# Layer 2 of each chunk moved behind its own layer 1, with one layer 0 in between

**Trace summary.** How to read it: one execution, slowest core, us unless ns; L and a number is a source line. 1 busy time by engine, 2 the same in 40 slices (tenths; PEclk the granted TensorE clock), 3 DMA queues, 4 the chain that set the end, 5 groups by cost and what they waited for, 6 DMA issues and landing times.

```text
span 661.9 us, 6362 instructions
## 1 busy us (share of the span) xinstructions
PE 607.4 (92%) x2022; PEld 381.7 (58%) x2022; DVE 545.1 (82%) x511; ACT 345.3 (52%) x397; POOL 532.3 (80%) x323
## 2 busy tenths in 40 slices
PE   0259688999999999999999999999999999999998
PEld 0026355655666666666666666666666666666643
DVE  2255749889899999999999999998999989899920
ACT  4032527455564656474656556464747465565412
POOL 6747577979999999999999999999899976576620
PEclk9978897999999999999999999999999999999999
DMA  6689944939494766859394949587695949290200
GB/s 228 163 200 276 253 129 113 273 111 281 132 294 138 246 200 184 260 144 295 103 284 117 284 125 291 147 242 202 180 265 145 277 111 266 108 290 5 68 1 0
DMA packets 58984, 122.96 MB, mean 186 GB/s; under 512 B 39243, under 2 KB 42315, under 8 KB 46582
## 3 DMA queue, kind: packets, MB, share of 16 engines
q1 hardware_dynamic: 52850, 117.63, 62.4%
q0 software_dynamic: 5120, 1.29, 1.6%
q10 hardware_dynamic: 980, 3.63, 1.5%
HBM read 120.58 MB, written 1.94 MB: 185 GB/s over the span
## 4 chain that ended last, share of the span: by engine, by line
PE 45%; POOL 22%; issue 13%; DMA 8%; SPq 6%; ACT 3%; DVE 2%; ACTq 0%; POOLq 0%
PE acc L745 42%; POOL z_lo L384 13%; POOL looked_up L372 10%; DMA pair_x<-x_scratch 4%; SPq L432 3%; DMA x_scratch<-looked_up 2%; SPq L459 2%; DMA looked_up<-in_table,rows_all 1%; ACT z_hi L561 1%; PE acc L814 1%; ACT hidden L539 1%; DVE z L666 1%; ACT direct L539 1%; DVE whole L666 1%; DVE z_lo L675 1%
## 5 line engine op out<-in xcount | busy, mean ns | idle before, releaser
L384 POOL TENSOR_TENSOR z_lo<-z,z_hi 128x1024 fp32r<-128x1024 f32 (+1 forms) x158 | 378.7, 2398 | 68.0 <-ACT z_hi L561 64.0
L745 PE MATMUL acc<-whole,w_whole 128*128 128x512 f32 (+1 forms) x542 | 251.9, 599 | 0.0
L561 ACT ACTIVATE z_hi<-z 128x1024 fp32r<-128x1024 f32 (+1 forms) x158 | 167.3, 1059 | 139.2 <-DVE z L666 94.5
L745 PE MATMUL acc<-z_hi,w_hi 128*128 128x512 f32 (+1 forms) x474 | 187.9, 478 | 13.7 <-ACT z_hi L561 13.7
L372 POOL DMA_INDIRECT looked_up<-in_table,rows_all x160 | 152.9, 956 | 29.7 <-issue 26.5
L666 DVE TENSOR_TENSOR whole<-field_x,hidden 128x1024 f32<-128x1024 f32 x128 | 154.9, 1211 | 11.6 <-PE acc L745 6.7
L666 DVE TENSOR_TENSOR z<-field_x,hidden 128x1024 f32<-128x1024 f32 x128 | 154.9, 1210 | 10.9 <-ACT hidden L539 10.9
L745 PEld LDWEIGHTS acc<-whole,w_whole 128*128 128x128 f32 (+1 forms) x542 | 103.8, 192 | 93.8 <-issue 85.4
L745 PE MATMUL acc<-z_lo,w_hi 128*128 128x512 f32 (+1 forms) x474 | 151.6, 401 | 6.4 <-POOL z_lo L384 4.5
L745 PE MATMUL acc<-z_hi,w_lo 128*128 128x512 f32 (+1 forms) x474 | 149.3, 397 | 0.0
L745 PEld LDWEIGHTS acc<-z_hi,w_hi 128*128 128x128 f32 (+1 forms) x474 | 90.2, 191 | 73.5 <-issue 48.3
(11 more groups left out here) (41 smaller groups left out, 78.3 us busy)
## 6 DMA issues: line engine op xcount, KB each, us to landing
field_x<-x_scratch SPq DMA_DIRECT2D x80, 512.0 KB, 5.1
field_x<-x_scratch SPq DMA_DIRECT2D x160, 256.0 KB, 6.0
pair_x<-x_scratch SPq DMA_DIRECT2D x16, 1170.0 KB
pair_x<-x_scratch SPq DMA_DIRECT2D x16, 468.0 KB
pair_x<-x_scratch SPq DMA_DIRECT2D x16, 234.0 KB
field_x<-in_w ACTq DMA_DIRECT2D x2, 1280.0 KB, 9.2
looked_up<-in_table,rows_all POOLq DMA_INDIRECT x160, 5.7
x_scratch<-looked_up SPq DMA_DIRECT2D x32, 40.0 KB
```

Of the source, the lines that this page charges most:

```text
L384: nc.gpsimd.tensor_tensor(z_lo[at, LO.slot(s, unit), 0:unit.n], z[at, Z.slot(s, unit), 0:unit.n], z_hi[at, HI.slot(s, unit), 0:unit.n].bit ...
L561: nc.scalar.activation(z_hi[at, slot, 0:unit.n], src, ACT.Copy).then_inc(hi_ready, 1)
L745: done = nc.tensor.matmul(dst, w[at, k], v[at, k], start=start and k == 0, stop=stop and k == unit.n - 1)
```

**Starting point.**

| what | before |
|---|---|
| time, median of 3 runs | 662.84 us (661.86 to 670.47) |
| the profiled execution: its own time, its span | 663.69 us, 661.9 us |
| PE busy in the span | 607.4 us (92%) |
| DVE, POOL, ACT busy | 545.1, 532.3, 345.3 us |
| PE busy from 0 to 140 us | 92.6 of 140 us |
| PE, DVE, POOL busy from 300 to 460 us | 159.54, 151.95, 151.07 of 160 us |
| ACT relu to `hidden`, 64x512, x64 | 649 ns each, two in a row for a layer |
| PE waited for ACT `z_hi` | 13.7 us in 5 waits, the longest 4.2 |
| PE waited for POOL `z_lo` | 4.5 us in 11 waits |

**Task.**

```
e = stack([tbl_f[ids[:, f]] for f in range(39)], axis=1)          # 512 x 39 x 16
h = e
for i, (W, b) in enumerate(zip(Ws, bs)):                          # 3 layers, 128 channels
    z = einsum('bfd,bgd->bfgd', e, h)
    cur = relu(einsum('bfgd,fgl->bld', z, W.reshape(39, Fk, 128)) + b[None, :, None])
    h, direct = (cur[:, :64], cur[:, 64:]) if i != 2 else (None, cur)
    outs.append(direct)
z = concatenate(outs, axis=1).sum(-1)                             # 512 x 256
h = relu(concatenate([z, dense_ctx], axis=1) @ W_top1 + b_top1)   # 272 -> 512
h = relu(h @ W_top2 + b_top2)                                     # 512 -> 256
y = h @ W_top3
```

**Change tried.** Layer 2 of chunk c is worked in step c, behind layer 1 of chunk c and layer 0 of chunk c+1. There are 16 steps; in the last there is no layer 0, and the rows of the top that take the dense inputs stand between layers 1 and 2. `hidden2` has one buffer in place of two, and layer 2 reads the `field_x` of the same chunk as layer 1. The loads of `field_x` are for two chunks ahead. The order in which GpSimd issues gathers, and the places in a step where accumulators are drained and components are summed, are new. At the start `field_x` of chunk 0 is loaded once `pair_x` of chunk 0 has landed.

```diff
-AHEAD_OF_STEP = {1: 0, 0: 1, 2: -1}
+AHEAD_OF_STEP = {1: 0, 0: 1, 2: 0}
...
-LAG = {1: 5, 0: 5, 2: 5}
+SUMS_OF_LAST = 3
+LAST_SUMS0 = 6
+DRAIN = {2: 4, 0: 2}
 AHEAD_GATHERS = 7
-CATCH_UP = 4
+GATHERS_AFTER = (1, 1, 1, 1, 1, 2, 0, 1, 1, 1)
...
-FIRST_PARTS = 3
+FIRST_PARTS = 2
...
         hidden1 = pb("hidden1", [P, COLS])
-        hidden2 = [pb(f"hidden2_{i}", [P, COLS]) for i in range(2)]
+        hidden2 = pb("hidden2", [P, COLS])
+        spare = pb("spare", [P, COLS])
         zp = pb("zp", [P, ZP_SLOTS, UNIT, COLS])
-        top1_acc = [zp[:, 0, 0], zp[:, 0, 1], hidden1[:], x_psum[:]]
-        top2_acc = [acc[0][:], acc[1][:]]
-        y_acc = hidden2[0][0:1]
+        top1_acc = [acc[LAST.u][:], hidden1[:], x_psum[:], spare[:]]
+        top2_acc = [zp[:, 0, 0], zp[:, 0, 1]]
+        y_acc = hidden2[0:1]
...
             for part in range(2):
                 load_pair_x(0, part)
+
+            sp.wait_ge(pair_x_loaded[1], PAIR_X_INC)
             for part in range(FIELD_PARTS):
                 load_field_x(0, 0, part)
                 if part == FIRST_PARTS - 1:
-                    store_x(BEFORE, 1, 1, 0)
+                    store_x(1)
...
-            def step(s):
-                if s.has(2):
-                    store_x(s, s.c + 2, s.u, s.turn + 1)
+            for s in STEPS[:-2]:
+                store_x(s.c + 2)
+                sp.wait_ge(x_stored[s.u], (s.turn + 2) * STORE_INC)
+
+                sp.wait_ge(*layer0_made(s.c + 1))
+                for part in range(2):
+                    load_pair_x(s.c + 2, part)
                 for part in range(FIELD_PARTS):
-                    if s.has(-1):
-
-                        wait_counted(s, *made(s, LAYER[2][(part + 1) * PART - 1]))
-                        if s.has(1):
-                            load_field_x(s.c + 1, 1 - s.u, part)
-                if s.c == CHUNKS - 1:
-                    load_top()
-                if s.has(2):
-                    wait_counted(s, x_stored[s.u], (s.turn + 2) * STORE_INC)
-
-                    wait_counted(s, *made(s, LAYER[0][-1]))
-                    for part in range(2):
-                        load_pair_x(s.c + 2, part)
-
-            run_steps(sp, step)
+
+                    sp.wait_ge(*made(s, LAYER[2][(part + 1) * PART - 1]))
+                    load_field_x(s.c + 2, s.u, part)
+            sp.wait_ge(*made(STEPS[-2], LAYER[2][-1]))
+            load_top()
...
+            for s in STEPS:
                 for i, unit in enumerate(s.units()):
                     high_part(s, unit)
-                    if i == X_TO_PSUM and s.has(1):
+                    if i == X_TO_PSUM and s.more:
                         x_to_psum(s.c + 1)
-                    if i == LAG[2] - 1 and s.has(-2):
-
-                        src = acc[1 if s.static and s.c == CHUNKS else s.u]
-                        finish_layer2(WHOLE.done(s.c - 1, LAYER[2][-1]), s.c - 2, src)
-                    if s.has(0) and i == s.behind(LAYER[1][-1], LAG[1]):
+                    if i == DRAIN[2] and s.c >= 1:
+                        finish_layer2(STEPS[s.c - 1])
+                    if unit is (LAYER[0] if s.more else LAYER[1])[-1]:
                         finish_layer1(s)
-                    if s.has(1) and i == s.behind(LAYER[0][-1], LAG[0]):
-                        finish_layer0(s, s.c + 1, 1 - s.u)
+                    if unit is LAYER[2][DRAIN[0]] and s.more:
+                        act.wait_ge(whole_used, WHOLE.done(s.c, LAYER[0][-1]))
+                        finish_layer0(s.c + 1, acc_of(0, s))
+            finish_layer2(LAST)
...
                     if unit.first and unit.layer == 2:
-                        dve.wait_ge(hidden_ready[1], s.c)
+
+                        if s.c >= 1:
+                            sum_layers01(s.c - 1)
+                            sum_layer2(s.c - 1)
+                        dve.wait_ge(hidden_ready[1], s.c + 1)
...
+                    if s is LAST and unit is LAYER[2][SUMS_OF_LAST]:
+                        sum_layers01(s.c)
...
+            for s in STEPS:
                 for unit in s.units():
...
+                    elif unit.first and unit.layer == 2:
+                        if s is LAST:
+
+                            pe.wait_ge(top_loaded, TOP_LOADS * 16)
+                            pe.wait_ge(drained[2], s.c)
+                            for m in range(TOP1 // P):
+                                top1(m, wt1d_sb, dense_sb, start=True)
+                        pe.wait_ge(drained[1], s.c + 1)
                     contract(s, unit)
...
+                    if s is LAST and unit is LAYER[2][LAST_SUMS0]:
+                        pe.wait_ge(summed01, CHUNKS)
+                        for m in range(TOP1 // P):
+                            top1(m, wt1_sb[:, 0], sums[:, 0])
 
             pe.wait_ge(summed2, CHUNKS)
             for m in range(TOP1 // P):
-                cols = slice(m * P, (m + 1) * P)
-                nc.tensor.matmul(top1_acc[m], wt1_sb[:, 1, cols], sums[:, 1], start=False, stop=True
-                                 ).then_inc(top1_done, 1)
+                top1(m, wt1_sb[:, 1], sums[:, 1], stop=True).then_inc(top1_done, 1)
```

More of the change, by code:

```diff
@@ L118, in __init__, with slot, done, free @@
         self.members = [u for u in UNITS if u.kind in kinds]
[L119 to L162, removed]
-FIRST_PARTS = 3
+        self.slots, self.index = slots, {}
+        for step in range(CHUNKS):
+            for u in self.members:
+                if step + AHEAD_OF_STEP[u.layer] < CHUNKS:
+                    self.index[step, u.place] = len(self.index)
+    def slot(self, c, u):
+        return self.index[c, u.place] % self.slots
+    def done(self, c, u):
+        return self.index[c, u.place] + 1
+    def free(self, c, u):
+        return self.done(c, u) - self.slots
+FIRST_PARTS = 2
 PART = 2
@@ L183, with __init__ @@
 class Step:
[L187 to L199, removed]
-    def units(self, kinds="NSD"):
[L203 to L213, removed]
+    def __init__(self, c):
+        self.c, self.u, self.turn = c, c % 2, c // 2
+        self.more = c + 1 < CHUNKS
+    def units(self, kinds="NSD"):
+        return [u for u in of_kinds(kinds) if self.c + AHEAD_OF_STEP[u.layer] < CHUNKS]
+STEPS = [Step(c) for c in range(CHUNKS)]
+LAST = STEPS[-1]
 def build(nc, ids, bases, table, w0a, w0b, w1, w2, cin_b, dense, wt1, wt2, wt3, bt1, bt2, out):
@@ L289, in build @@
         hidden1 = pb("hidden1", [P, COLS])
-        hidden2 = [pb(f"hidden2_{i}", [P, COLS]) for i in range(2)]
+        hidden2 = pb("hidden2", [P, COLS])
+        spare = pb("spare", [P, COLS])
         zp = pb("zp", [P, ZP_SLOTS, UNIT, COLS])
-        top1_acc = [zp[:, 0, 0], zp[:, 0, 1], hidden1[:], x_psum[:]]
-        top2_acc = [acc[0][:], acc[1][:]]
-        y_acc = hidden2[0][0:1]
+        top1_acc = [acc[LAST.u][:], hidden1[:], x_psum[:], spare[:]]
+        top2_acc = [zp[:, 0, 0], zp[:, 0, 1]]
+        y_acc = hidden2[0:1]
         def acc_of(layer, s):
[L299 to L303, removed]
             return acc[s.u if layer == 0 else 1 - s.u]
-        sp_passed = sem("sp_passed")
+        first_acc = acc[1]
         rows_loaded = sem("rows_loaded")
@@ L351, in made @@
             ring, ready = {"N": (WHOLE, whole_ready), "S": (Z, z_ready), "D": (ZP, zp_ready)}[unit.kind]
-            return ready, ring.done(s.key, unit)
+            return ready, ring.done(s.c, unit)
         def layer0_made(c):
@@ L377, in low_part @@
             def low_part(s, unit):
-                pool.wait_ge(hi_ready, HI.done(s.key, unit))
-                if LO.must_wait(s, unit):
-                    pool.wait_ge(split_used, LO.free(s.key, unit))
+                pool.wait_ge(hi_ready, HI.done(s.c, unit))
+                if LO.free(s.c, unit) > 0:
+                    pool.wait_ge(split_used, LO.free(s.c, unit))
                 at = slice(0, unit.rows)
                 nc.gpsimd.tensor_tensor(
-                    z_lo[at, LO.slot(s, unit), 0:unit.n], z[at, Z.slot(s, unit), 0:unit.n],
-                    z_hi[at, HI.slot(s, unit), 0:unit.n].bitcast(F32), ALU.subtract).then_inc(z_split, 1)
+                    z_lo[at, LO.slot(s.c, unit), 0:unit.n], z[at, Z.slot(s.c, unit), 0:unit.n],
+                    z_hi[at, HI.slot(s.c, unit), 0:unit.n].bitcast(F32), ALU.subtract).then_inc(z_split, 1)
             gathered = 0
@@ L403, in _, with store_x @@
                 gather_next()
-            def step(s):
+            for s in STEPS:
                 for k, unit in enumerate(s.units("S")):
                     low_part(s, unit)
-                    gather_next()
-                    if k == 0 and 1 <= s.c <= CATCH_UP:
+                    for _ in range(GATHERS_AFTER[k]):
                         gather_next()
-            run_steps(pool, step)
         @block.sync
         def _(sp):
[L418 to L425, removed]
+            def store_x(c):
+                u, turn = c % 2, c // 2
                 def store(first_row, j0, j1, lanes):
@@ L550, in high_part @@
```

(146 more changed lines are left out.)

13 lines of the change are left out of this document (6 added, 7 removed).

**Estimate beforehand.** The prediction took TensorE to bound the middle and summed 662.8 - 10 (start) + 2 (middle) - 2 (tail) - 3 (pair_x first) to about 649.5 us, between 640 and 661; faster by over 2% 0.5, within 2% 0.42.

**After the run.** The edit cost 2.3% of the run time.

The changed kernel takes 676.48 us (median of 4, 676.33 to 678.51), the kernel before 664.29 us beside it; the ratio is 1.0229, with a 95% interval of 1.018 to 1.0279. It is slower, by about 2%. The profiled execution took 676.38 us, its span is 674.6 us against 661.9 us.

What follows compares the result with a forecast made beforehand.

Steps and rivals of the forecast that it cites:

- What bounds the middle: From 300 to 460 us: TensorE bounds the kernel, 159.54 of 160 us busy, so gains lie at the start and in the tail.
- It fits narrowly: Middle, layer 1 to layer 2: the hidden2 chain takes about 7.5 us, TensorE's third pass comes at about 7.8; 2 us charged.
- the strongest way to the other side: Middle: the narrow fit fails by 1.5 us a step, 16 steps lose 24 us, for 672 us; slower by over 2% 0.08.
- The start, 10 us and 3 us: Start: layer 2 of chunk 0 fills TensorE's waits, 10 us gained; pair_x of chunk 0 loaded ahead of field_x may give 3 more.
- Both waits of 4 us: Start: TensorE waits 4.20 us before layer 1 of chunk 1 and 4.11 us before the middle of layer 0 of chunk 2.
- The tail, 2 us net: Tail: 6.7 us go, four matmuls inside layer 2 cost 3.5 us, the gap about 1 us beyond the dense ones; net gain 2.
- The 6.7 us: Tail: the last sum is ready at 640.5, but its matmuls start at 647.24 behind eight others; this wait goes.
- free but for 1 us: Last step: the dense matmuls lie in the gap, which costs about 1 us beyond them.
- the four matmuls inside layer 2: Tail: the four matmuls for layers 0 and 1 cost 3.5 us inside layer 2.

**Why the prediction was wrong.**

**The main cause.** The changed kernel has ScalarE drain layer 0 of the next chunk (the relus that empty the accumulator, 2.05 us) before it makes the high part of the second split unit of layer 2, whose product is ready when the drain begins (414.76 and 414.78). In each settled step GpSimd, which makes the low part from the high one, then idles 1.86 us, and TensorE waits 1.19 us for that low part. With that drain alone one unit later the 1.86 us were gone, the step fell from 38.02 to 36.14 us (35.59 in the kernel before) and the time from 676.5 to 654.5 us.

The late high part costs twice. About 1.2 us a step is TensorE's wait itself: in the changed kernel's steps without gathers, where GpSimd has time to spare, it still waited 1.23 us and the step was 36.80 us. Another 1.2 us comes from GpSimd. It has 35.3 us of work in a step (ten low parts of 2.4 us and ten gathers of 0.96 us, with 0.16 to 0.30 us between them) that TensorE ran in 35.6 us, so it cannot catch up, and its later low parts are late too. With one gather alone moved into the idle time the step was 36.84 us and the time 662.9 us: this second part went and the first stayed. Before the 1.86 us GpSimd idles another 0.77 us, by the trace because the fresh `hidden2` comes late. In a kernel that did not wait for it, a late load of `pair_x` took its place, so what this wait costs is argued, not shown.

**What bounds the middle.** The prediction said TensorE, by its 159.54 of 160 us busy. That was true of the kernel before, whose settled steps show no wait of TensorE, and said nothing of how near the next engine stood. GpSimd's 151.07 of 160 us busy looked like 9 us to spare; with the spaces around its gathers it had 0.28 us a step. The sign was in the kernel before: its steps with one gather more took 36.56 us against 35.59. A second gather behind the first takes 1.26 us; less the 0.28 us to spare that is the 0.97 us. The Trainium skill, Perfetto Trace Analysis, section Identifying the Most-Contended Engine, takes occupancy as a fair measure for GpSimd and asks for other measures for TensorE. Here occupancy hid how tight GpSimd was: it was busy 139.84 of 160 us in the changed kernel, and its load still made 1.2 us of each settled step. The same page of the Trainium skill, Optimization Strategy, says to look for the gaps of the engine and at what releases them; that is what found the cause.

**"It fits narrowly", 0.1 to 0.2 us a step, 2 us in all.** This is the step that failed. The prediction laid the chain from the end of layer 1 to the first low part of layer 2 (two relus, products, a high part and a low part, about 7.5 us) beside TensorE's layer 0, and charged almost nothing. For the first split unit that held: the chain took 7.3 us (408.80 to 416.11) and TensorE hardly waited there. The second split unit was not followed. ScalarE's two microseconds of draining layer 0 stand in front of it, and TensorE waited 1.19 us for its low part. And the fit was tried against TensorE alone, while GpSimd's idle time could not be made up later. A settled step cost 2.4 us more, and the 13 steps 26 us and not 2. As the strongest way to the other side the prediction named a misfit of 1.5 us a step with GpSimd and VectorE near their limits, giving 672 us, at a chance of 0.08 for anything slower by over 2%. That is near to what happened, with GpSimd as the tight one: VectorE was busy 33.72 of the 38.00 us of a step.

**The start, 10 us and 3 us.** Right in its direction and near in size: by the end of layer 2 of chunk 1 the changed kernel was 15.6 us ahead. Both waits of 4 us are gone. Loading `pair_x` of chunk 0 ahead of `field_x` did not start the first layer earlier (VectorE's first product is at 27.72 against 27.21 us), but its second part landed sooner and the next products began at 31.57 in place of 34.51 us. What this gave by itself was not run alone.

**The tail, 2 us net.** The 6.7 us that the top's matmuls no longer wait for came exactly (22.8 against 16.1 us from the last drain to the end). The cost was under-counted: the last step has no layer 0, so the gap of 3.7 us between layers 1 and 2 is new time, though the dense matmuls fill it. The prediction counted it as free but for 1 us, because the dense matmuls lay there; but their time had been booked as saved in the 6.7 us already. Together with the four matmuls inside layer 2 (about 3.4 us) and the waits for low parts, the last two layers took 9.0 us more, and the end was a loss of 2.3 us.

**The sum.** The forecast's terms add up to 649.8 us, where 649.5 is given; that changes nothing. Measured: start -15.6, steps +26.0, last layers +9.0, tail -6.7: +12.7 us of span, where -13 us was forecast.

**What to carry to other kernels.**

When the busiest engine is full, count the work of the next ones in a period with the spaces between instructions, not by busy time: a new wait of the second engine is free only up to its spare time. When a dependence is shortened, list what the in-order engines between have queued at that point, and put drains of finished results behind the work that the tight engine waits for, even where the drain is ready first. Short work of the tight engine that depends on nothing (here a gather) belongs in the hole that is left.

**What the runs showed of the hardware.**

- The elementwise subtraction that makes a low part of 128x1024 took GpSimd 2.40 us and VectorE 1.22 us (there with one operand in PSUM), a ratio of 1.97. The Trainium skill, GPSIMD Engine Reference, Key points, says about two; the trace agrees.
- A gather keeps GpSimd for 0.96 us busy, but between two low parts it takes 1.13 us, and a second gather behind the first takes 1.26 us (410.75 to 412.01 in the changed kernel). Busy time leaves these spaces out: ten low parts and ten gathers are 33.6 us busy and 35.3 us of a step.
- In the top, pairs of float32 matmuls of 16 rows that alternate with pairs of 128 rows start 1.05 us apart in the kernel before; pairs of 16 rows that follow each other start 0.85 to 0.97 us apart in the changed one. No run shows why.
